# Attention scores from projected q and k, with the high and low parts stacked over the partitions, in an adaLN block with attention and MoE

### What does this kernel compute?

```python
h = _layernorm(x, axis=-1) * (1 + ca) + sa
q = jnp.einsum('btc,hcd->bhtd', h, Wq)
k = jnp.einsum('btc,hcd->bhtd', h, Wk)
v = jnp.einsum('btc,hcd->bhtd', h, Wv)
scores = jnp.einsum('bhtd,bhsd->bhts', q, k) / 8 + bias[None]     # D = 64
scores = jnp.where(causal[None, None], scores, -jnp.inf)
w = jax.nn.softmax(scores, axis=-1)
out = jnp.einsum('bhts,bhsd->bhtd', w, v)                         # heads joined, then out @ Wp + bp
x = x + ga * attn
h = _layernorm(x, axis=-1) * (1 + cb) + sb
x = x + gb * ffn(h)                                               # router, 8 experts, layer norm
```

### What does the change do?

The combined matrix is dropped. Wq (with the scale) and Wk are split into high and low parts once, and each step projects k and q of its four heads, two heads to a tile of 128 partitions, by the same number of three-pass products as before. ScalarE and VectorE evict them into `k_pairs` and `q_pairs`, q in reversed token order. Eight SBUF to SBUF transfers of each step then build the operands of the scores: `q_stack` holds for one head the 64 rows of q's high part over the 64 rows of its low part, and `k_stack` holds k's high part (and in another tile its low part) twice, on either half of the partitions. A score tile is then two passes of depth 128, one with k's high part and one with its low part, head by head. The transfers are on the sync queue. Some early loads are cut up and issued in later steps, and the load of `b2_bc` moves behind the experts' weights.

```diff
--- before.py
+++ after.py
         HI, LO = 0, 1
         attn = ExitStack()
-        A_r = sb("A_r", [P, 2, H, C], f32r, attn)
+        wqk_r = sb("wqk_r", [P, 2, 2, H * D], f32r, attn)
...
-        hTq = sb("hTq", [P, 2, 2, T], f32r, attn)
-        kT = sb("kT", [P, 2, 2, HG, T], f32r, attn)
+        k_pairs = sb("k_pairs", [P, 2, HG // 2, T], f32r, attn)
+        q_pairs = sb("q_pairs", [P, 2, HG // 2, T], f32r, attn)
+        q_stack = sb("q_stack", [P, 2, 2, HG // 2, T], f32r, attn)
+        k_stack = sb("k_stack", [P, 2, 2, 2, HG // 2, T], f32r, attn)
...
+        def tiles_of_q(ap):
+            return ap.rearrange("p j (t n) -> p (j t) n", n=P)
...
+        def stacked(n):
+            return 64 * (n // 2 + 1)
...
-            sp.dma_start(bias_sb[:, :, :], bass.AP(band_dram.tensor, 0, [[1, P], [BAND, H], [1, T]])
-                         ).then_inc(ld_bias, 16)
+            def bias_of(g):
+                sp.dma_start(bias_sb[:, HG * g:HG * g + HG, :],
+                             bass.AP(band_dram.tensor, HG * g * BAND, [[1, P], [BAND, HG], [1, T]])).then_inc(ld_bias[g], 16)
+            def mod_rest(lo, hi):
+                sp.dma_start(mod[:, lo:hi, :, :].rearrange("p b a n -> p b (a n)"),
+                             mod_dram[lo:hi, :].partition_broadcast(P)).then_inc(ld_modr, 16)
+            bias_of(0)
             sp.dma_start(wv[:, :, :], Wv.rearrange("h c d -> c h d")).then_inc(ld_wp, 16)
             sp.dma_start(wp_sb[:, :, :], Wp.rearrange("(g p) n -> p g n", p=P)).then_inc(ld_wp, 16)
-            sp.dma_start(mod[:, 2:, :, :].rearrange("p b a n -> p b (a n)"), mod_dram[2:, :].partition_broadcast(P)
-                         ).then_inc(ld_modr, 16)
...
+            def step(m, at, w):
+                if has(at, 0):
+                    r = m % 2
+                    if m >= 2:
+                        sp.wait_ge(s_ready, 3 * (m - 2) + 3)
+                    sp.wait_ge(k_copied, 2 * m + 1)
+                    for odd in range(2):
+                        for rows in (slice(0, D), slice(D, P)):
+                            sp.dma_start(k_stack[rows, r, odd, :, :, :].rearrange("p a j t -> p (a j t)").bitcast(f32),
+                                         k_pairs[D * odd:D * odd + D, :, :, :].rearrange("p a j t -> p (a j t)").bitcast(f32)
+                                         ).then_inc(k_stacked[r], 16)
+                    sp.wait_ge(k_copied, 2 * m + 2)
+                    for odd in range(2):
+                        for a, rows in ((HI, slice(0, D)), (LO, slice(D, P))):
+                            sp.dma_start(q_stack[rows, r, odd, :, :].rearrange("p j t -> p (j t)").bitcast(f32),
+                                         q_pairs[D * odd:D * odd + D, a, :, :].rearrange("p j t -> p (j t)").bitcast(f32)
+                                         ).then_inc(q_stacked[r], 16)
+                if 0 <= at < NHG - 1:
+                    bias_of(at + 1)
+                if 1 <= at < 4:
+                    mod_rest(2 * at, 2 * at + 2)
...
-                if at == 1:
-                    pool.wait_ge(ld_modr, 16)
+                if 4 <= at < 10 and at % 2 == 0:
+                    pool.wait_ge(ld_modr, 8 * at - 16)
...
-                    for k in (HI, LO):
-                        nc.gpsimd.tensor_copy(hTq[:, w_at(at) % 2, k, :].rearrange("p (t n) -> p t n", n=P),
-                                              flip(hTk[:, w_at(at) % 2, k, :].bitcast(f32))).then_inc(hTq_made, 1)
-                if at < B - 1:
-                    input_of(at + 1)
+                if at == 0:
+                    input_of(1)
+                if 4 <= at < 2 + B:
+                    input_of(at - 2)
...
-            for q in range(8):
-                weights_out(q)
+            act.wait_ge(ld_w, 32)
+            for k in range(2):
+                nc.scalar.activation(wqk_r[:, HI, k, :], wqk[:, k, :, :].rearrange("p h d -> p (h d)"), ACT.Copy,
+                                     scale=(SCALE, 1.0)[k]).then_inc(wqk_high, 1)
...
-                    for k in range(2):
-                        act.wait_ge(k_ready, 2 * m + k + 1)
-                        if at >= 2:
-                            act.wait_ge(s_ready, 3 * (m - 2) + 3)
-                        nc.scalar.activation(
-                            kT[:, at % 2, HI, 2 * k:2 * k + 2, :].rearrange("p h t -> p (h t)"),
-                            banks[:, KU[k], :], ACT.Copy).then_inc(k_high, 1)
+                    act.wait_ge(k_ready, 2 * m + 1)
+                    if at >= 1:
+                        act.wait_ge(k_stacked[(m - 1) % 2], stacked(m - 1))
+                    nc.scalar.activation(k_pairs[:, HI, :, :].rearrange("p j t -> p (j t)"),
+                                         banks[:, KU[0], :], ACT.Copy).then_inc(k_high, 1)
+                    act.wait_ge(k_ready, 2 * m + 2)
+                    if at >= 1:
+                        act.wait_ge(q_stacked[(m - 1) % 2], stacked(m - 1))
+                    nc.scalar.activation(tiles_of_q(q_pairs[:, HI, :, :]), flip(banks[:, KU[1], :]),
+                                         ACT.Copy).then_inc(k_high, 1)
...
-            for q in range(8):
-                weights(q)
...
                     if k == 0:
-                        pe.wait_ge(k_copied, 2 * n + 2)
-                        if (at - LAG_S) % NHG == 0:
-                            pe.wait_ge(hTq_made, 2 * w + 2)
+                        pe.wait_ge(k_stacked[r], stacked(n))
+                        pe.wait_ge(q_stacked[r], stacked(n))
                     if at - LAG_S > 0 or k == 2:
                         pe.wait_ge(biased, 8 * n + (-2, 0, 4)[k])
-                    tile = 0 if k == 0 else 1
-                    mm3(banks[:, SP_[(3 * at + k) % 2], :],
-                        lambda a: hTq[:, par, a, tile * P:(tile + 1) * P],
-                        lambda a: kT[:, r, a, :, 0:P] if k == 0 else kT[:, r, a, 2 * k - 2:2 * k, :],
-                        True, True).then_inc(s_ready, 1)
+                    rows, keys = (slice(0, P), P) if k == 0 else (slice(P, T), T)
+                    for i, h in enumerate(range(HG) if k == 0 else (2 * k - 2, 2 * k - 1)):
+                        j, odd = divmod(h, 2)
+                        for a in (HI, LO):
+                            last = mm(banks[:, SP_[(3 * at + k) % 2], i * keys:(i + 1) * keys],
+                                      q_stack[:, r, odd, j, rows], k_stack[:, r, odd, a, j, 0:keys],
+                                      start=a == HI, stop=a == LO)
+                    last.then_inc(s_ready, 1)
...
                         for j in range(2):
                             last = mm3(banks[:, KU[k], j * T:(j + 1) * T],
-                                       lambda a: A_r[:, a, HG * (at % NHG) + 2 * k + j, :],
+                                       lambda a: wqk_r[:, a, 1 - k, P * (2 * (at % NHG) + j):P * (2 * (at % NHG) + j + 1)],
                                        lambda a: hTk[:, w_at(at) % 2, a, :], True, True)
                         last.then_inc(k_ready, 1)
...
-                    for k in range(2):
-                        dve.wait_ge(k_high, 2 * m + k + 1)
-                        part = [kT[:, at % 2, a, 2 * k:2 * k + 2, :].rearrange("p h t -> p (h t)")
-                                for a in (HI, LO)]
-                        low(part[LO], banks[:, KU[k], :], part[HI]).then_inc(k_copied, 1)
-                        ln2(at, w, 7 + k)
+                    dve.wait_ge(k_high, 2 * m + 1)
+                    low(k_pairs[:, LO, :, :].rearrange("p j t -> p (j t)"), banks[:, KU[0], :],
+                        k_pairs[:, HI, :, :].rearrange("p j t -> p (j t)")).then_inc(k_copied, 1)
+                    ln2(at, w, 7)
+                    dve.wait_ge(k_high, 2 * m + 2)
+                    low(tiles_of_q(q_pairs[:, LO, :, :]), flip(banks[:, KU[1], :]), tiles_of_q(q_pairs[:, HI, :, :])
+                        ).then_inc(k_copied, 1)
+                    ln2(at, w, 8)
```

More of the change, by code:

```diff
@@ L87, in adaln_attention_moe_kernel @@
         br_bc = sb("br_bc", [P, E])
-        b2_bc = sb("b2_bc", [P, E, C])
         wr_sb = sb("wr_sb", [P, E])
@@ L116, in adaln_attention_moe_kernel @@
         HIGH, LOWER, SAME, ABOVE, REST = range(5)
-        passing = sb("passing", [P, NT, CANDS, E], bf16)
         slot_base = sb("slot_base", [P, NT, E])
@@ L135, in adaln_attention_moe_kernel @@
         gate_row = sb("gate_row", [P, NT, 2])
-        y_base = sb("y_base", [P, 2, 3, C])
         HI, LO = 0, 1
         attn = ExitStack()
-        A_r = sb("A_r", [P, 2, H, C], f32r, attn)
+        wqk_r = sb("wqk_r", [P, 2, 2, H * D], f32r, attn)
         G = sb("G", [P, H, C], f32, attn)
@@ L166, in adaln_attention_moe_kernel @@
         wqk = sb("wqk", [P, 2, H, D], f32, start)
-        wqT = sb("wqT", [P, H // 2, C], f32, start)
-        wkT = sb("wkT", [P, H // 2, C], f32, start)
         wmod_sb = sb("wmod_sb", [P, MODS * C], f32, start)
@@ L173, in adaln_attention_moe_kernel @@
```

(134 more changed lines are left out.)

### Where does the old version spend its time?

How to read it: one execution, slowest core, us unless ns; L and a number is a source line. 1 busy time by engine, 2 the same in 40 slices (tenths; PEclk the granted TensorE clock), 3 DMA queues, 4 the chain that set the end, 5 groups by cost and what they waited for, 6 DMA issues and landing times.

```text
span 468.8 us, 8001 instructions
## 1 busy us (share of the span) xinstructions
PE 386.4 (82%) x2530; PEld 328.4 (70%) x2531; DVE 326.1 (70%) x1321; ACT 267.6 (57%) x806; POOL 196.5 (42%) x219
## 2 busy tenths in 40 slices
PE   3678999999999999999999999997446748999400
PEld 1667898888887987897898898786345523888300
DVE  3867777778777778778778877865576582566266
ACT  1448887887787877876987887684110001344004
POOL 3039666642633642552544435333200007775500
PEclk9979999999999999999999999999859759999955
DMA  9895000000000000000000000000089005350053
GB/s 197 277 317 120 2 1 1 2 0 2 1 1 1 2 1 1 1 1 1 1 2 0 2 2 0 3 0 2 0 211 324 7 2 45 47 29 21 4 179 89
DMA packets 34297, 22.26 MB, mean 47 GB/s; under 512 B 15528, under 2 KB 31288, under 8 KB 34128
## 3 DMA queue, kind: packets, MB, share of 16 engines
q1 hardware_dynamic: 32016, 19.89, 15.4%
q0 software_dynamic: 1280, 1.67, 3.9%
q10 hardware_dynamic: 960, 0.20, 0.2%
HBM read 17.16 MB, written 5.57 MB: 48 GB/s over the span
## 4 chain that ended last, share of the span: by engine, by line
PE 55%; DVE 21%; ACT 9%; DMA 6%; issue 5%; SPq 2%; POOL 1%; POOLq 0%; ACTq 0%; DVEq 0%
PE banks L805 10%; PE banks L703 8%; PE banks L705 8%; PE banks L704 8%; PE banks L744 6%; PE banks L916 5%; ACT S L580 5%; PE banks L904 4%; ACT pT L593 3%; DVE kT L1075 3%; DMA mod<-mod_dram 2%; PE banks L863 2%; DVE pT L1075 2%; DVE nw L955 2%; DVE S L1070 2%
## 5 line engine op out<-in xcount | busy, mean ns | idle before, releaser
L484 POOL TENSOR_TENSOR S<-S,rowinv 128x512 f32<-128x512 f32 x64 | 93.9, 1469 | 139.2 <-DVE rowinv L1091 139.2
L580 ACT ACTIVATE S<-S,rowmin 128x128 f32<-128x128 f32 (+1 forms) x256 | 113.5, 447 | 43.5 <-DVE rowmin L1070 43.5
L1075 DVE TENSOR_TENSOR pT<-banks,pT 128x512 fp32r<-128x512 f32 x96 | 66.2, 690 | 42.9 <-ACT pT L593 42.9
L1070 DVE CUSTOM_DVE_ANT_0 S<-banks,bias_sb 128x128 f32<-128x128 f32 (+1 forms) x256 | 76.0, 352 | 18.8 <-PE banks L705 18.7
L593 ACT ACTIVATE pT<-banks 128x512 fp32r<-128x512 f32 x96 | 56.2, 586 | 8.5 <-PE banks L744 8.4
L805 PE MATMUL banks<-uT,G 128*128 128x256 f32 x256 | 60.4, 379 | 0.0
L744 PE MATMUL banks<-ident,S 128*128 128x128 f32 x384 | 57.6, 272 | 1.6 <-DVE pT L1075 1.0
L644 ACT ACTIVATE gT<-banks,b_sb 128x320 f32<-128x320 f32 x32 | 16.9, 527 | 68.2 <-PE banks L904 67.9
L805 PEld LDWEIGHTS banks<-uT,G 128*128 128x128 f32 x256 | 46.2, 190 | 5.0
L744 PEld LDWEIGHTS banks<-ident,S 128*128 128x128 f32 x384 | 45.5, 140 | 5.6 <-DVE pT L1075 1.5
L703 PE MATMUL banks<-pT,h_r 128*128 128x512 f32 (+1 forms) x128 | 43.8, 342 | 6.5 <-DVE kT L1075 3.7
(11 more groups left out here) (216 smaller groups left out, 743.8 us busy)
## 6 DMA issues: line engine op xcount, KB each, us to landing
mod<-mod_dram SPq DMA_DIRECT2D x1, 2304.0 KB, 10.7
bias_sb<-band_dram SPq DMA_DIRECT2D x1, 2048.0 KB, 10.0
w_sb<-in_L_ffn_W_dram SPq DMA_DIRECT2D x1, 2048.0 KB, 13.5
y_got<-ye_dram SPq DMA_DIRECT2D x4, 512.0 KB, 5.5
ye_dram<-zeros SPq DMA_DIRECT2D x1, 1024.0 KB, 15.4
h_dram<-hn SPq DMA_DIRECT2D x1, 1024.0 KB, 6.9
ye_dram<-hn SPq DMA_DIRECT2D x1, 1024.0 KB, 9.3
out_dram<-out_sb SPq DMA_DIRECT2D x4, 256.0 KB, 2.3
```

What stands on the lines that cost most here:

```text
L484: t_(part, part, rowinv[:, r, HG * k:HG * k + HG].unsqueeze(2) .to_broadcast([P, HG, hi - lo]), op=ALU.mult).then_inc(normed, 1)
L580: nc.scalar.activation(part, part, ACT.Exp, scale=-1.0, bias=rowmin[:, r, k:k + 1], accum_out=rowsum[:, r, k:k + 1]).then_inc(expd, 1)
L1070: v.tensor_tensor_reduce(out=dst, in0=src, in1=row, scale=-1.0, scalar=3e38, op0=ALU.add, op1=ALU.min, accum_out=rowmin[:, r, col:col + 1] ...
L1075: return v.tensor_tensor(dst, src, high.bitcast(f32), op=ALU.subtract)
```

### How long did it take before?

| | |
|---|---|
| time, median of three | 470.53 us |
| profiled execution | 470.58 us, its span 468.8 us |
| TensorE busy (PE) | 386.4 us, 82% of the span, 2530 matmuls |
| VectorE busy (DVE) | 326.1 us, 70% |
| ScalarE busy (ACT) | 267.6 us, 57% |
| GpSimd busy (POOL) | 196.5 us, 42% |
| chain that ended last | PE 55%, DVE 21%, ACT 9%, DMA 6% |

### Did it help?

New time over old: 1.0697, so slower.

The kernel takes 503.37 us after the change (median of four runs, 501.98 to 505.91), against 470.58 us before: 1.0697 times as long, with a 95% interval of 1.0673 to 1.0721. That is 33 us slower and outside the range of 460 to 493 us. The profiled execution took 504.38 us, its span 502.5 us.

The account below looks back on a forecast made before the run. TensorE was taken as the limit in steady attention (busy 97.39 of 100 us). On the kernel before, 17 us for the scores, +1 us for the start and nothing for the copies gave 487 us, range 460 to 493.

Parts of the forecast that it names:

- Its 17 us: Attention's scores: eight 128-column passes at 0.22 us each raise a step by 0.5 us, 32 x 0.5 = 17 us.
- the transfers' term: Each attention step's copies, eviction to scores: 1.5 MB in some 7.5 us, just enough within a 9.2 us step; nothing added.
- The rival that ends faster: Attention's scores: a 128-column pass costs 0.12 us, saving 0.3 us a step; kernel ends near 462 us; chance 0.36.
- The +1 us for the start and the end: Kernel's start: lost products of the combined matrix and GpSimd's early wait for the modulation's load, together taken as +1 us.

### Why was the prediction wrong?

The main cause of the 33 us: each of the 32 steps copies 1,536 KB from SBUF to SBUF, the copies take 9.0 us from the first issue to the last landing in the steady part and longer in the early steps, and the scores wait for them. With the copies left out and everything else of the change kept, the kernel took 470.84 us (0.9977 times before); with half their bytes and as many issues, 479.29 us; with four transfers of twice the size in place of eight, 522.11 us; with two buffers for what is copied, 502.97 us, no better than the 503.37 us of the change.

**The forecast was slower, but for a reason that did not hold, so its direction was luck.** Its 17 us came from one term: eight score passes of 128 columns at 0.22 us each, which no row had priced, taken from plain f32 matmuls of 256 columns at 0.43 us (four of the program's, which the trace records as eight, in 1.73 us). In the kernel after, the chain of waits has twelve passes, eight of 128 columns and four of 256, in 1.47 us, 0.12 us each:

```profile
190.68 1.47 PE banks L757 x12
...
193.64 0.48 PE banks L757 x4
```

So the narrow pass costs as much as a 256-column one: not twice as much, as was assumed, nor half. The sixteen passes take 1.47 + 0.48 = 1.95 us where the nine wide ones took 9 x 0.23 = 2.07 us, and the forecast had 2.6: this term should have been a small gain. The narrow pass has a weight load of its own, and the loads of the twelve passes, which overlap the matmuls, take 1.43 to 1.44 us in the timeline, 0.12 us each; that the load is what holds the pass at 0.12 us was not tried by itself. The Trainium skill, "TensorE: Matmul & The Clock Gate", section "Back-to-back issue gap", gives about 81 ns for a matmul of N = 128 in a stream with its weight loads; the float32r passes here take 0.12 us, and the measurement decides.

**The step that failed most is the transfers' term, which the sum put at nothing.** The prediction took 7.5 us for 1.5 MB, from a load of 2 MB that landed in 10.0 us, held it against a step of 9.2 us and called it just enough; only the start got +1 us, for other reasons. Measured, the 33 us went when the transfers did. Three things were wrong in the term.

- The size: 9.0 us, not 7.5, from the first issue to the landing that the scores waited for. The 2 MB load was one transfer from device memory; this is eight inside SBUF, k's issued before q's, and the scores need the last, whose issue ends 6.9 us after the first began. Which of these differences makes the 9.0 us was not shown. Between 200 and 300 us the DMA engines are busy for only 0.68 of the time, so a free queue on average says little: what counts is the way from one eviction to one landing.
- The comparison with a mean step. The mean of 9.2 us was right for the steady part (9.25 measured; another sentence of the prediction has 8.7), but the steps before took 8.2, 8.9, 9.6 and 10.3 us in turn. Copies that need 9.06 us lengthen the two short ones to 9.1 and the long ones give nothing back; that is most of the 9.4 us lost between the tenth and the last step.
- The early steps. GpSimd's first normalisation of the softmax weights follows the first scores. It came at 44.84 us in place of 37.73, 7.1 us later: the first scores waited 5.18 us, by the profile for q's copies, and started at 39.48 us, where they started at 33.62 without the copies. From that start to the normalisation took 5.36 us against 4.02; the clock, below, is the likely reason for these 1.3 us. In the next nine steps 17.6 us more were lost, so 24.7 of the 33.7 us of the span were gone by the tenth step. There the copies share the DMA engines with the pieces of the bias and the modulation: between 30 and 60 us these engines were busy 0.94 of the time at 241 GB/s, one copy of k took 8.87 us to land against 4.5 in the median, and a step took up to 15.3 us. That the loads make the copies slow was not tried by itself. Without the copies the first normalisation starts at 37.64 us, as before, and 1.7 us are lost by the tenth step; so of the 24.7 us, 23.0 go with the copies, and the other 1.7 belong to the rest of the change.

On the rate of such copies, the Trainium skill, "DMA: Bandwidth & Descriptors", section "Where 436 GB/s comes from", has SBUF to SBUF transfers bound by a fabric of 435 GB/s. Copies and loads together reached 241 GB/s here at a busy share of 0.94, so an estimate from that page's figure, 1.57 MB at 435 GB/s or 3.6 us, would have been much too short beside the 9.0 us measured.

**The rival that ends faster had a false size too.** It priced the narrow pass at 0.12 us, which was right, and promised about 462 us with transfers that keep up, from 0.3 us saved in a step. Its own prices give half of that: 16 x 0.12 = 1.92 us against 2.07, so 0.15 us a step, 5 us in all and about 466 us; measured, the passes differ by 2.07 - 1.95 = 0.12 us. With no transfers at all the kernel took 470.84 us, beside 471.79 for the kernel before on that chip, and the gain in a step is 9.25 - 9.16 = 0.09 us. Only the two short steps of four gained (8.06 and 8.66 us without transfers, 8.2 and 8.9 before), while the longer ones stayed at 9.6 and 10.3 us. So TensorE's score passes do not set the length of every step, which its busy share of 97% hid. The +1 us for the start and the end did not show either: without the transfers the first normalisation came at 37.64 us against 37.73.

**The clock** is no part of the forecast's sum and, as far as these traces show, a small part of the loss. At 28 us, after a start with little work on TensorE, 256-column passes are 0.21 us apart in place of 0.12; the granted clock was 0.50 there, the lower of its two levels of 1.2 and 2.4 GHz. Without the copies they are 0.21 us apart at 28 us too, though its profile puts the granted clock at 1.00 there. What differs comes next. In the profiled execution of the change TensorE had nothing to do while it waited for the first copies, and between 38 and 46 us the granted clock was 0.50; without the copies it was 1.00 there. The first twelve score passes took 2.90 us in the one and 1.61 in the other, which is about the 1.3 us above. What the lower clock costs beyond that was not separated. The four executions of the changed kernel differ in it: 0.895 and 0.896 over the span in two, whose spans are 504.0 and 502.5 us, 0.923 and 0.924 in the other two, with 500.4 and 500.1 us: 2 to 4 us, small beside 33.

### What carries over to other kernels?

Saving passes on TensorE by moving data inside SBUF puts the DMA engines into the loop: price the way from the eviction to the last landing, issues included, and hold it against the shortest step and the early ones, not against the mean step or a busy share. A matmul with half the columns need not cost half: when the same product is cut into more passes, count the passes at the price of a pass with its weight load. To find which part of a transfer hurts, halve the bytes and the issues in separate kernels, and leave the transfers out in a third, which also shows what the rest of the change is worth. Look in the trace whether the halved thing did halve: with half as many issues the queue was held for 5.8 us in place of 6.9, and with half the bytes in as many issues for 4.95 us.

### What was not expected of the hardware?

Four transfers of twice the size took longer than eight with the same bytes: 6.6 and 6.7 us to landing against 4.5 and 3.4, and 522.11 us in all against 503.37. What in the larger transfers is slower stays open. A float32r pass of 128 columns starts 0.12 us after the one before it, just as a pass of 256 columns does.
